# Routing each tile of tokens beside the attention of later tiles, with small GpSimd operations

### What is the reference?

```python
q, k, v = heads(layernorm(x)), heads(ctx), heads(ctx)      # 8 heads of width 8
x = x + tanh(g_xattn) * (softmax(q @ k.T / sqrt(8)) @ v)
xt = layernorm(x).reshape(1024, 256)
top_w, top_idx = top_k(xt @ gate_w.T, 2)
top_w = softmax(top_w)
for e in range(8):
    h = silu(xt @ w1[e].T) * (xt @ w3[e].T)                # 704 wide
    y = y + combine[:, e:e + 1] * (h @ w2[e].T)
x = x + tanh(g_ffn) * y
```

### What does the change do?

Each of the tiles 0 to 6 is routed on its own while later tiles are in attention. GpSimd computes an inverse root by a power and one Newton step, normalises the tile, computes the destination slots with small operations that wait one for the other, and issues the scatter of a tile's rows two tiles later, and codes in pairs of tiles. TensorE's transposes, logits and ranks of a tile stand in steps of the pipeline. VectorE moves the transposed tile out of PSUM and picks its two experts, and ScalarE copies logits and ranks. The clears of slots go to SyncE's queue in steps 3 to 10, as does the keeping of the residual. SyncE asks for the rows of the next expert ahead of the codes of this one. The loops over steps are written out.

```diff
@@ -247,7 +243,7 @@
-        BATCH = [range(0, NT - 2), range(NT - 2, NT)]
+        WEIGHED = [(0, 17), (2, 25), (4, 33), (6, None)]
...
-            for c in range(4):
+            def clear_rows(e):
...
+                if e == 0:
+                    sp.wait_ge(S["zero_set"], 1)
+                sp.dma_start(xs_dram[e * REGION:e * REGION + CAP, :].rearrange("(p n) d -> p n d", n=3),
+                             zero[0:CAP // 3, :].unsqueeze(1).broadcast_to([CAP // 3, 3, L])).then_inc(S["rows_clear"], 16)
...
+            def keep_x1(t):
+                if t < NT - 1:
+                    sp.wait_ge(S["x1_kept"], t + 2)
+                else:
+                    sp.wait_ge(S["x1_done"], NT)
+                sp.dma_start(acc_dram[t * P:(t + 1) * P, :], x_sb[:, t * L:(t + 1) * L]).then_inc(S["acc_in"], 16)
+            for c in range(NU):
                 spread_k(0, c)
                 if c == 0:
                     rest = cx_sb[:, L:].rearrange("p (t l) -> p t l", l=L)
                     sp.dma_start(rest, cx_v[:, 1:, :]).then_inc(S["cx_in"], 16)
-                load_weights(0, c)
-            with sp.Fori(0, parts // 4 - 1) as p:
-                for c in range(4, 8):
-                    spread_k(p, c)
-                    load_weights(p, c)
-            for c in range(parts, NU):
-                spread_k(0, c)
+                if 3 <= c < 3 + E:
+                    clear_rows(c - 3)
+                if c < parts:
+                    load_weights(0, c)
+                if c % 4 == 3 and c >= 11:
+                    keep_x1((c - 11) // 4)
...
             sp.wait_ge(S["codes_out"], 16 * TOPK * NT)
             load_codes(0, main_rows(0))
+            load_rows(1, main_rows(1))
             for e in range(1, E):
-                load_rows(e, main_rows(e))
+                if e + 1 < E:
+                    load_rows(e + 1, main_rows(e + 1))
                 load_codes(e, main_rows(e))
...
-            nc.gpsimd.memset(zero[:], 0.0).then_inc(S["zero_set"], 1)
             nc.gpsimd.memset(pair2[:], 0.0).then_inc(S["x1_kept"], 1)
+            nc.gpsimd.memset(newton[:, 3:4], -0.5)
+            turns = [0]
+            def link(ins):
+                turns[0] += 1
+                ins.then_inc(S["pool_route"], 1)
+                pool.wait_ge(S["pool_route"], turns[0])
...
+                pool.wait_ge(S["x2_aggr"], t + 1)
+                nc.gpsimd.tensor_copy(x_sb[:, t * L:(t + 1) * L], att[:])
+                nc.gpsimd.tensor_copy(mv2[:, t, :], pair2[:]).then_inc(S["x1_kept"], 1)
+            def inverse_root(t):
+                v, y, u = newton[:, 0:1], newton[:, 1:2], newton[:, 2:3]
+                pool.wait_ge(S["x1_kept"], t + 2)
+                link(nc.gpsimd.tensor_scalar(v, mv2[:, t, 1:2], EPS, None, ALU.add))
+                link(nc.gpsimd.tensor_tensor(y, v, newton[:, 3:4], ALU.pow))
+                link(nc.gpsimd.tensor_tensor(u, y, y, ALU.mult))
+                link(nc.gpsimd.tensor_tensor(u, u, v, ALU.mult))
+                link(nc.gpsimd.tensor_scalar(u, u, -0.5, 1.5, ALU.mult, ALU.add))
+                link(nc.gpsimd.tensor_tensor(rstd1[:, t:t + 1], y, u, ALU.mult))
...
-            for t in range(1, NT):
-                if t >= 4:
-                    finish_tile(t - 4)
+            def choose(t):
+                pool.wait_ge(S["pick_done"], t + 1)
+                nc.gpsimd.tensor_tensor(picks[:, t, :], pick[:, t % 3, 0, :], pick[:, t % 3, 1, :],
+                                        ALU.add).then_inc(S["picks_done"], 1)
+            def place(t):
+                pool.wait_ge(S["lgr_done"], t + 2 + (t == NT - 2))
+                link(nc.gpsimd.tensor_tensor(rank[:], lgr[:, t + 1, 1, :], c_of("regions"), ALU.add))
+                link(nc.gpsimd.tensor_tensor(prod[:], pick[:, t % 3], rank[:].unsqueeze(1).broadcast_to([P, TOPK, E]),
+                                             ALU.mult))
+                for n in (4, 2, 1):
+                    link(nc.gpsimd.tensor_tensor(prod[:, :, 0:n], prod[:, :, 0:n], prod[:, :, n:2 * n], ALU.add))
+                link(nc.gpsimd.tensor_copy(pos[:, t, :], prod[:, :, 0]))
...
+            for t in range(1, 4):
                 pool.wait_ge(S["cx_in"], 16)
                 if t >= 2:
                     pool.wait_ge(S["proj_done"], 4 * t - 4)
                     pool.wait_ge(S["v_done"], t - 1)
                 nc.gpsimd.tensor_copy(cxr[:, t % 2, :], cx_sb[:, t * L:(t + 1) * L]).then_inc(S["cxr_done"], 1)
...
+                if t == 1:
+                    nc.gpsimd.memset(zero[:], 0.0).then_inc(S["zero_set"], 1)
+            pool.wait_ge(S["cst_in"], 16)
             pool.wait_ge(S["slots_in"], 32)
-            pool.wait_ge(S["code_ready"], 2)
-            for t in range(NT):
-                send_codes(t)
+            for k in range(NT - 1):
+                finish_tile(k)
+                if k < NT - 2:
+                    inverse_root(k)
+                    layernorm_out(k)
+                if k + 4 < NT:
+                    t = k + 4
+                    pool.wait_ge(S["proj_done"], 4 * t - 4)
+                    pool.wait_ge(S["v_done"], t - 1)
+                    nc.gpsimd.tensor_copy(cxr[:, t % 2, :], cx_sb[:, t * L:(t + 1) * L]).then_inc(S["cxr_done"], 1)
+                if k >= 2:
+                    place(k - 2)
+                    if k == 2:
+                        pool.wait_ge(S["rows_clear"], 16 * E)
+                    send_rows(k - 2)
+                if k >= 1:
+                    choose(k - 1)
+                if k == 4:
+                    send_codes(0)
+                if k == 5:
+                    send_codes(1)
+            place(NT - 3)
+            send_rows(NT - 3)
+            choose(NT - 2)
+            place(NT - 2)
+            send_rows(NT - 2)
+            pool.wait_ge(S["pos_done"], 1)
+            send_rows(NT - 1)
+            send_codes(2)
+            send_codes(3)
             def add_rows(n):
...
-                if 22 <= c < 22 + E:
-                    clear_rows(c - 22)
-                if c == 28:
-                    root(3, slice(0, NT - 2))
-                if c >= 29:
-                    turned_early(c, 1)
+                for n, (a, at) in enumerate(WEIGHED[:3]):
+                    if c == at:
+                        weights(n)
+                if c == NU + 1:
...
-            def turned_early(c, late):
-                t = 2 * (c - 29) + late
-                if t < NT - 2:
-                    move_xnT(t)
+            def move_logits(c):
+                t = (c - 11) // 4
+                if c % 4 == 3 and 0 <= t < NT - 1:
+                    act.wait_ge(S["lgp_done"], t + 1)
+                    new = 2 if 1 <= t < NT - 2 else 1
+                    nc.scalar.copy(lgr[:, t, 0:new, :], ps_lg[:, 0:new, :]).then_inc(S["lgr_done"], 1)
...
-            weights(0)
-            root(4, slice(NT - 2, NT))
-            move_xnT(NT - 2)
-            move_xnT(NT - 1)
-            weights(1)
+            root(4, slice(NT - 1, NT))
+            act.wait_ge(S["rT_done"], 1)
+            nc.scalar.copy(xnT[:], ps_turn_last).then_inc(S["xnT_done"], 1)
+            act.wait_ge(S["rank_done"], 2)
+            nc.scalar.copy(lgr[:, NT - 1, 1, :], ps_rank_six).then_inc(S["lgr_done"], 1)
+            weights(3)
...
-                if c == 28:
-                    dve.wait_ge(S["x1_kept"], NT - 1)
-                    V.tensor_scalar(std1[:, 0:NT - 2], mv2[:, 0:NT - 2, 1], EPS, None, ALU.add).then_inc(S["xn_eps"], 1)
-                if c == 29:
-                    deviations(3, 0, NT - 2)
...
+                    if tile == NT - 1:
+                        dve.wait_ge(S["xn2_done"], NT - 1)
                     V.tensor_scalar(att[:], ps_t, bv_sb, gt[:, 0:1],
                                     ALU.add, ALU.mult).then_inc(S["att_done"], 1)
+                    if tile >= 1:
+                        V.tensor_copy(xnT[:], ps_turn).then_inc(S["xnT_done"], 1)
...
-            def choose(n):
-                if n == 0:
-                    dve.wait_ge(S["pv_done"], NU - 1)
...
+            def top_two(t):
+                dve.wait_ge(S["lgr_done"], t + 1 + (t >= NT - 2))
+                V.max(top8[:, t, :], lgr[:, t, 0, :]).then_inc(S["top_done"], 1)
+                dve.wait_ge(S["top_done"], t + 1)
+                V.max_index(idx8[:, t % 2, :], top8[:, t, :], lgr[:, t, 0, :]).then_inc(S["idx_done"], 1)
+                dve.wait_ge(S["idx_done"], t + 1)
+                V.tensor_tensor(pick[:, t % 3], c_of("iota_e").unsqueeze(1).broadcast_to([P, TOPK, E]),
+                                idx8[:, t % 2, 0:TOPK].unsqueeze(2).broadcast_to([P, TOPK, E]),
+                                ALU.is_equal).then_inc(S["pick_done"], 1)
...
+            def routing(c):
+                t = (c - 12) // 4
+                if c % 4 == 0 and 0 <= t < NT - 2:
+                    top_two(t)
+                for n, (a, at) in enumerate(WEIGHED[:3]):
+                    if c == at:
+                        differ(n)
```

(200 more changed lines are left out.)

67 lines of the change are left out of this document (15 added, 52 removed).

### What did one profiled run look like?

One profiled execution on the slowest core, in us unless ns is written; L12 is line 12 of the kernel. 1 busy time (PEld: TensorE's weight loads), 2 busy tenths in 40 slices (PEclk: granted clock), 3 DMA queues, 4 the chain that ended last, 5 costly groups with the idle time before them and its releaser, 6 DMA issues. The chain is left out here.

```text
span 384.5 us, 7097 instructions
## 1 busy us (share of the span) xinstructions
PE 321.6 (84%) x2428; PEld 254.3 (66%) x2428; DVE 200.5 (52%) x557; ACT 148.0 (38%) x270; POOL 90.8 (24%) x99
## 2 busy tenths in 40 slices
PE   3478999999999999967740194999999999999980
PEld 2267787878787878756530072778787878788760
DVE  3858889898889898842451011223233332323230
ACT  2327776767676767665530010020202011111100
POOL 6000001000000000043167773313140404031231
PEclk9759999999999999989955579799999999999997
DMA  6544544454444565321622201031212212131205
GB/s 209 182 138 146 152 142 148 154 148 156 143 157 143 154 176 169 83 80 31 234 86 107 86 3 31 5 58 14 49 17 47 31 33 31 33 37 28 30 10 139
DMA packets 25363, 36.72 MB, mean 95 GB/s; under 512 B 7008, under 2 KB 20320, under 8 KB 25312
## 3 DMA queue, kind: packets, MB, share of 16 engines
q1 hardware_dynamic: 18544, 28.39, 23.8%
q0 software_dynamic: 4352, 5.53, 8.0%
q10 hardware_dynamic: 2432, 2.36, 2.4%
HBM read 24.18 MB, written 9.00 MB: 86 GB/s over the span
## 5 line engine op out<-in xcount | busy, mean ns | idle before, releaser
L672 DVE TENSOR_REDUCE mraw<-bank 128x2 f32<-128x512 f32 x128 | 84.5, 678 | 9.4 <-PE bank L897 8.5
L897 PE MATMUL bank<-kz,qs 128*128 128x256 f32 x256 | 60.6, 334 | 8.3 <-DMA kz<-ks 6.4
L527 ACT ACTIVATE work_a<-ps_st 128x1024 f32<-128x1024 f32 x64 | 62.9, 1024 | 1.7 <-PE ps_st L906 1.7
L458 POOL DMA_INDIRECT acc_dram<-work_a,cg x24 | 35.6, 1484 | 106.1 <-DVE work_a L864 85.2
L897 PEld LDWEIGHTS bank<-kz,qs 128*128 128x128 f32 x256 | 41.9, 200 | 16.8 <-issue 4.1
L1086 PE MATMUL ps_st<-work_a,w_sb 128*128 128x288 f32 x192 | 51.7, 413 | 0.0
L1086 PE MATMUL bank<-work_a,w_sb 128*128 128x288 f32 x160 | 43.9, 414 | 0.9 <-DVE work_a L841 0.9
L1086 PEld LDWEIGHTS ps_st<-work_a,w_sb 128*128 128x128 f32 x192 | 37.4, 195 | 10.7
L906 PE MATMUL ps_st<-q,kz 128*128 128x256 f32 x256 | 38.6, 294 | 0.0
L913 PE MATMUL ps_x<-work_a,work_b 128*32 128x256 f32 x512 | 37.0, 387 | 0.6 <-issue 0.6
L1086 PEld LDWEIGHTS bank<-work_a,w_sb 128*128 128x128 f32 x160 | 30.8, 193 | 9.2 <-DVE work_a L841 1.0
(11 more groups left out here) (126 smaller groups left out, 457.1 us busy)
## 6 DMA issues: line engine op xcount, KB each, us to landing
w_sb<-in_wts SPq DMA_DIRECT2D x28, 544.0 KB, 3.8
kz<-ks SPq DMA_DIRECT2D x128, 32.0 KB, 1.9
xs_dram<-zero ACTq DMA_DIRECT2D x8, 288.0 KB, 3.2
w_sb<-in_wts SPq DMA_DIRECT2D x1, 2176.0 KB, 9.0
work_a<-xs_dram SPq DMA_DIRECT2D x8, 256.0 KB, 2.7
acc_dram<-x_sb POOLq DMA_DIRECT2D x8, 128.0 KB, 3.3
x_sb<-in_xin SPq DMA_DIRECT2D x1, 896.0 KB, 6.7
cx_sb<-in_ctx SPq DMA_DIRECT2D x1, 896.0 KB, 5.7
```

The costliest lines, as they stand in the source:

```text
L458: nc.gpsimd.indirect_dma_start(out=acc_dram, out_offset=bass.IndirectOffsetOnAxis(ap=cg[0:many, m, 0:1], axis=0), in_=ys[0:many, m, :], in ...
L527: nc.scalar.activation(es[:, c % 2, 2 * pair:2 * pair + 2, :, :].rearrange("p h k q -> p (h k q)"), ps_st[:, 2 * pair:2 * pair + 2, :].rea ...
L672: V.tensor_reduce(mraw[:, v % 2, h, :], turn_bank(v, h)[:].rearrange("p (k f) -> p k f", k=2), AX, ALU.max).then_inc(S["max_done"], 1)
L897: ins = mm(turn_bank(v, h)[:, qc * L:(qc + 1) * L], lhsT=qs[:, v % 4, qc * P:(qc + 1) * P], rhs=kz[:, v % 4, h, :], start=True, stop=True)
```

### How long did it take before?

| what | value |
| --- | --- |
| median of 3 runs | 386.79 us (386.59 to 388.3) |
| the profiled execution's own time | 386.43 us |
| its span | 384.5 us |
| PE busy | 321.6 us, 84% |
| DVE busy | 200.5 us, 52% |
| ACT busy | 148.0 us, 38% |
| POOL busy | 90.8 us, 24% |

### What was predicted before the run?

The prediction took TensorE, with VectorE close behind, to bound the attention and GpSimd's issues to set the time after it. It summed 386.8 - 15 + 4.5 to about 376 us, range 367 to 385 us.

### What happened to the run time?

| what | before | after |
| --- | --- | --- |
| median of the runs made side by side | 386.69 us (384.25 to 388.3) | 370.64 us (368.88 to 370.83) |
| span of the profiled execution | 384.5 us | 369.0 us |
| PE busy | 321.6 us | 318.7 us |
| DVE busy | 200.5 us | 202.8 us |
| ACT busy | 148.0 us | 144.8 us |

A forecast was written before the change was run, and what follows sets the result against it.

The forecast's parts named there:

- The row scatters: Between attention and first expert: last row scatter issued 6 to 8 us earlier relative to the attention's end.
- The wait ahead of the second expert: TensorE's 5.75 us idle before the second expert: removed by asking for its rows ahead of codes.
- eight late codes: Code scatters left behind the attention: cost about 10 us, hidden behind the first expert.
- The clock: During the experts: an undisturbed clock gives perhaps 2 us more.
- The price inside the steps: Attention steps: about 1.2 us of TensorE and of VectorE work per tile, about 8 us over seven tiles.
- The late steps: Last attention steps: lose batch work and a table-load pair, some 5 us; wait about 1.5 us for GpSimd's picks.
- The attention's net price: Attention: added work per tile less the relief in the late steps, 4 to 5 us net.
- The gain behind it: Behind the attention: earlier row scatters, no second-expert wait and a steadier clock, about 15 us gained.
- The strongest way to a slower kernel: Attention: per-tile waits for GpSimd's and ScalarE's small steps, clears delaying keys; 3 us per tile, about 391 us; slower 0.10.

### Why the kernel became faster than forecast, and where the forecast failed

**The main cause.** The kernel became faster because most of GpSimd's scatters no longer stand between the attention and the experts. GpSimd issues 16 scatters of rows and 16 of codes at about 1.27 us each, and before, all but the first of them stood behind the attention: the row scatters ahead of the first expert, the code scatters beside it. The change moves most of them under the attention and leaves 4 row scatters and 8 code scatters behind it. With only the row scatters of five tiles put back to the end, the changed kernel took 383.52 us instead of 370.64. That is 12.9 us of the 16.05 us gained. With only the codes of four tiles put back, it took 375.36 us, 4.7 us more. The two overlap and are not to be added: their sum is more than the whole gain.

**The row scatters.** The forecast said that the last row scatter would be issued 6 to 8 us earlier relative to the attention's end. It was issued 18.53 us behind tile 7's statistics, the end of the attention, before and 8.48 us behind them after, which is 10.05 us earlier: this size was too small. The forecast had counted the row scatters of tiles 5, 6 and 7 in the tail. In the trace those of tile 5 were issued at 190.64 and 192.06 us, ahead of tile 7's statistics at 194.63, so four remained. The gain in the start of the first expert was smaller, 8.09 us (24.01 us before and 15.92 us after), since 1.93 us were lost again in a place that the forecast did not have: from the request for the first expert's rows to its transposes it took 4.99 us instead of 3.06. That 8.09 us lie at the forecast's upper edge of 8 us is luck: two misses nearly cancel.

**The wait ahead of the second expert.** The forecast gave 5.75 us for it and said that rows asked for ahead of codes would remove it. The wait was gone, and since the first expert's own work took 0.58 us longer, the stretch to the second expert shrank by 5.17 us. But this step failed in its cause. For the first two experts the change keeps the old order: the first expert's codes are asked for, then the second's rows. What removed the wait was that eight fewer code scatters stood at the end, so that the codes had landed at 215.51 us, with the first expert's work running until 226.95 us. With all 16 code scatters at the end and the change's own order, the wait was back with 3.29 us. With the second expert's rows really ahead of the codes it was gone, and the kernel took 370.9 us. Either remedy is enough alone, and the change has only the first. The forecast did say that eight late codes would be hidden behind the first expert, which is the remedy at work, but it did not credit them with this wait. So it was luck that this wait went away as forecast.

**The clock.** The forecast added perhaps 2 us for a clock that is not disturbed. The granted clock behind the gap was 0.85 over 21 us before, and 1.00 over 20 us in the changed kernel, where the 12 down matmuls took 2.79 us instead of 4.21. From the second expert's transposes to the end, 2.43 us were gained. This was right.

**The price inside the steps.** The forecast charged 1.2 us for each of seven tiles, some 8 us. Each full period between tiles grew from 19.4 to 20.6 us, five of them by 5.98 us in sum. The rate was right. The term was too large by 2 us, since only five whole periods lie in the part where TensorE and VectorE are full. Writing out the loops gave nothing back: done alone on the kernel before, it took 386.99 us.

**The late steps.** This term was mis-sized as well. The forecast gave back 5 us for the batch of routing work that leaves the late steps and charged 1.5 us for a new wait, so 3.5 us net. The late steps, from tile 5's statistics to tile 7's, shrank by 5.12 us, from 31.63 to 26.51 us. The batch had cost 8.84 us there, as the kernel before showed with its batch moved behind the attention: 22.79 us. The changed kernel stays 3.7 us above that. One piece of it is a wait of 2.51 us of TensorE for the normalisation of tile 6. The forecast had 1.5 us and named GpSimd's picks of tile 5. They do stand in this chain: VectorE had chosen the experts by 186.08 us, and GpSimd added up the picks only at 187.90 us, behind the row scatters of tile 4. What the forecast left out came behind them. GpSimd works out the roots of tiles 0 to 5 only, and tile 6's root stands on ScalarE, behind the copy of tile 5's ranks and a table load of 1.28 us.

The timeline of the changed kernel shows this chain: VectorE's choice for tile 5, the last row scatter of tile 4, the picks of tile 5 by GpSimd, its ranks by TensorE, ScalarE's copy, table load and root, VectorE's normalisation, TensorE's transposes.

```profile
185.90 0.18 DVE L821 TENSOR_TENSOR pick<-cst,idx 128x16 f32<-128x16 f32 x1
...
186.91 0.96 POOL L449 DMA_INDIRECT xs_dram<-cx_sb,pos  x1 [0.30 <-issue]
...
187.90 0.21 POOL L433 TENSOR_TENSOR picks<-pick 128x8 bf16<-128x8 f32 x1
...
188.33 0.17 PE L1002 MATMUL ps_st<-picks,beforeb 128*128 128x8 bf16 x1
188.54 0.17 ACT L604 COPY lgr<-ps_st 128x8 f32<-128x8 f32 x1
188.72 1.28 ACT L540 ACT_TABLE_LOAD   x1
...
190.01 0.20 ACT L540 ACTIVATE std<-std 128x1 f32<-128x1 f32 x1
190.25 0.16 DVE L679 RECIPROCAL rstd<-std 128x1 f32<-128x1 f32 x1 [2.07 <-ACT std L540]
190.45 0.41 DVE L861 TENSOR_SCALAR cx_sb<-att,pair,rstd 128x256 f32<-128x256 f32 x1
...
191.01 0.66 PE L985 MATMUL bank<-cst,cx_sb 128*128 128x128 f32 x2 [2.51 <-DVE cx_sb L861]
```

**The sum.** The attention's net price was forecast as 4.5 us and came to 0.2 us (-0.67 + 5.98 - 5.12). The gain behind it was forecast as 15 us and came to 15.7 us (8.09 + 5.17 + 2.43). That is why the kernel ended at 370.64 us and not at 376. The strongest way to a slower kernel that the forecast named did not come about: waits in every tile for the small steps of GpSimd and ScalarE, and clears that delay the spread keys. In a middle window of 40 us TensorE was still busy for 39.58 us. The spread's median from issue to landing rose from 1.9 to 2.3 us, and TensorE's idle time that ended with it stayed at about 6 us over the kernel (6.4 before, 6.1 after).

**What stays open.** Which engine sets the 1.2 us by which each period grew was not tried. Over four periods, VectorE's busy time rose from 68.98 to 72.90 us and TensorE's from 77.66 to 81.85 us, about 1 us a tile each, so the traces do not tell them apart. The three kernels with scatters put back to the end ran 1.6, 1.1 and 0.3 us late by tile 7's statistics, and why was not looked into. Nor was why the first expert's rows came later behind their request: it took 3.0 to 4.3 us to the transposes in the kernel before and its variants with the root or the batch moved, and 4.7 to 5.7 us in the changed kernel and its variants. How the 3.7 us left in the late steps divide beyond the wait of 2.51 us was not tried either.

### What carries over to other kernels?

Look for a queue of fixed-price issues between two stages: here 32 scatters at about 1.27 us, whatever they carried. Here it was worth moving them under work bound elsewhere, even though the routing that moved along cost the full stage 1.2 us a tile. When a load waits in order behind another one, ask which of two remedies is at work, an earlier end of what it waits for or another order. Reading the order in the code and putting back one of them at a time tells.

### What did the runs show of the hardware?

- A scatter of 128 rows took GpSimd 0.97 us in the mean and 0.30 us of issue with rows of 1 KB, and 0.96 us and 0.30 us with 8 bytes each, in the kernel before. In the changed kernel the means were 1.03 and 0.97 us.
- GpSimd's power of one column took 0.57 us and that of six columns 1.38 us, and its other operations on so few elements about 0.2 us, with some 0.28 us from the start of one to the start of the next where each waits for the one before.
- A table load of ScalarE took 1.28 us. In the kernel before it began right behind the cast ahead of it and the root followed at once, with 0.1 us idle at most. The Trainium skill, "ScalarE: Activation LUTs", section "What ACT_TABLE_LOAD costs", gives about 1283 ns for the load and about 1380 ns more for a drain. The trace agrees with the first by its 1.28 us. A second share of that size does not stand in its rows, and the measurement decides. With the root given to GpSimd and the pair of loads gone from the late steps, the kernel before took 385.03 us, 0.5% less.
